# Rows normalised once into the table, roots for twelve batches inside the last attention steps, and the last batch in a PSUM bank of its own, in an audio tower kernel

## The chip, the core and the metric

The kernel runs as one program on one core of a Trainium2 chip. Its engines are TensorE (PE), VectorE (DVE), ScalarE (ACT), GpSimd (POOL) and SyncE (SP), which issues most of the DMA transfers. Each engine runs its own list of instructions in order and waits on semaphores for the others. The metric is the device time of one execution in microseconds (us), as a median of runs.

## What is computed

The reference, cut to its shape:

```python
h = conv_and_project(x)                       # 16 batches of 128 tokens, 256 features (float32)
h = h + attention(layernorm(h))               # 16 heads of 16, rotary halves, causal, @ Wc
n = layernorm(h).reshape(-1, 256)             # 2048 tokens
s = softmax(n @ router_w + router_b)          # 8 experts
G, idx = top_k(s.T, 512)                      # each expert takes its 512 best tokens
eo = relu(n[idx] @ w1 + b1) @ w2 + b2
y = zeros_like(n).at[idx].add(eo * G[..., None])
h = h + y
```

## The kernel before, in words

`resid` holds the features of the 16 batches (`NB`), 128 tokens on the partitions and 256 columns each. The kernel has four stages.

The first makes the features and the weights of attention. The second, **attention**, runs batches through `step(b, ...)`, of which each engine has its own version (L603 on PE, L880 on DVE, L1298 on ACT); step `b` scores batch `b`, finishes batch `b−1`'s values and adds batch `b−2` to `resid` (`add_attention`, L870). On DVE it begins with `divide(b−2)` (L861) and ends with `stats(b−2)` (L778), the statistics for the second normalisation. The values of a batch, their transposition (`yn_t`) and their output projection (`out_proj`) all use the PSUM bank `tail`, so `values(b)` (L561) waits until batch `b−1` was added (`h2_ready`). Probabilities are split into a high half (ACT, `high_p`) and a low half (`low_p`, L367) in float16. The low halves of batches 0 to 14 and the first one of batch 15 are computed on POOL, the last on DVE. Step 15 is the last one.

The third stage is the **router**. Mean and variance come from `aggregate` (L784). The inverse root is Newton's method: `inverse_roots` (L349) takes 14 small dependent operations, `early_root` (L940) 11 fused ones. Roots of batches 0 to 13 are computed on DVE (`early_roots`, L874, from L1026), those of 14 and 15 (`LATE = 2`) on POOL (L1472). Then the batches go in eight groups of two through a pipeline: DVE normalises a group into one of two buffers `x2` (`norm2`, L1015), PE transposes it with four float32 products into `front` or `qk_ps` (`x2_t`, L586), ACT copies the high half (`high_x2T`, L1278), DVE subtracts for the low half (`low_x2T`, L1020), and PE multiplies by the router's weights as three products of float16 halves (`router`, L594), logits to `v_ps`. PE's order is `x2_t(g)`, `router(g−1)`; the middle groups run in loops (L668, L1039, L1380). POOL, once it has the roots, normalises all 16 batches a second time into `rows` (L1475 to L1477), the first 256 columns of the table of tokens; SP stores the table in DRAM (L423) when the rows and the scores (copied at L1097) are there.

Then DVE finds each expert's threshold in ten rounds (L1086): two comparisons of all scores with seven candidates (L1089), a count on PE (L686), a few small operations. PE fills each round with seven products that nobody reads (`keep_busy`, L676). Ranks and one-hot products give the list of tokens (`save_list`, L1160), and POOL gathers the rows of expert 0 from the table (`gather`, L1421), which waits for `table_in` and `list_saved`.

The fourth stage runs the eight **experts** and adds their output with indirect DMAs.

Of the kernel before, what the change touches and what calls it, by code (L numbers as in the profile page):

```python
# [55 lines left out]
LATE = 2  # L56
# [24 lines left out]
def build(nc, a, out, table):  # L81
    with ExitStack() as ctx:  # L82
# [11 lines left out]
        tail = ctx.enter_context(nc.psum_tensor("tail", [P, 512], F32))  # L94
        out_bank = [front, qk_ps, ring[1][:, 512:1024], ring[1][:, 0:512]]
# [62 lines left out]
        x2 = [sb(f"x2_{i}", [P, 2, C]) for i in range(2)]  # L158
# [96 lines left out]
        late_root = sem("late_root")  # L255
# [29 lines left out]
        rows_ready = sem("rows_ready")  # L285
# [97 lines left out]
        def _(sp):  # L383
# [37 lines left out]
            sp.wait_ge(rows_ready, 1)  # L421
# [19 lines left out]
        def _(pe):  # L441
# [119 lines left out]
            def values(b, p, half):  # L561
                pe.wait_ge(p_lo[half], at(b, 1))
                pe.wait_ge(v_lo, at(b, 1))
                pe.wait_ge(h2_ready, b)
                for n in range(8 * half, 8 * half + 8):
                    h = 8 * half + 2 * (n % 4) + n // 4 % 2
                    o = tail[:, 32 * h:32 * h + DH + 1]
# [5 lines left out]
            def yn_t(b):  # L573
                pe.wait_ge(yn_ready, at(b, 1))
                ynf = flat(yn[:, :, :])
                for k in range(CT):
                    x = tr(tail[:, k * P:(k + 1) * P], ynf[:, k * P:(k + 1) * P], ident[:, :])
                x.then_inc(ynT_ready, 1)

            def out_proj(b):  # L580
                pe.wait_ge(ynT_saved, at(b, 1))
                for k in range(CT):
                    x = mm(tail[:, C:2 * C], ynT[:, k, :], wc[:, k, :], start=k == 0, stop=k == CT - 1)
                x.then_inc(attn_ready, 1)

            def x2_t(g, p):  # L586

                pe.wait_ge(x2_ready, at(g, 1))
                pe.wait_ge(x2T_lo, at(g, -1))
                for i in range(2 * CT):  # L590
                    x = tr((front, qk_ps)[p][:, i * P:(i + 1) * P], flat(x2[p][:, :, :])[:, i * P:(i + 1) * P], ident[:, :])  # L591
                x.then_inc(x2T_ready, 1)

            def router(g, p):  # L594
                pe.wait_ge(x2T_hi, at(g, 1))
                pe.wait_ge(x2T_lo, at(g, 1))
                for b in range(2):
                    for n, (i, j, k) in enumerate(split_terms):
                        x = mm(v_ps[:, bass.ds((2 * g + b) * E, E)], x2T[p][:, i, b, k, :], wr_parts[:, j, k, :],
                               start=n == 0, stop=n == len(split_terms) - 1)  # L600
# [64 lines left out]
            pe.wait_ge(wr_lo, 1)  # L665
            x2_t(1, 1)
            router(0, 0)
            with pe.Fori(2, NB // 2 - 1, 2) as g:  # L668
                x2_t(g, 0)
                router(g - 1, 1)  # L670
                x2_t(g + 1, 1)
                router(g, 0)
            router(NB // 2 - 1, 1)
# [96 lines left out]
        def _(ve):  # L770
# [90 lines left out]
            def divide(b):  # L861
                ve.wait_ge(pv_done[1], at(b, 1))
                y = tail[:, :].rearrange("q (h d) -> q h d", h=H)
# [6 lines left out]
            def add_attention(b):  # L870
                ve.wait_ge(attn_ready, at(b, 1))
                tt(feat(b), tail[:, C:2 * C], feat(b), ALU.add).then_inc(h2_ready, 1)  # L872

            def early_roots():  # L874

                ve.wait_ge(s_stats2, NB - LATE)
                aggregate(range(NB - LATE), s_root, 1)
                inverse_roots(ve, s_root, 1, slice(0, NB - LATE))
# [136 lines left out]
            def norm2(g, p):  # L1015
                ve.wait_ge(x2T_ready, at(g, -1))
# [562 lines left out]
```

## Time and profile before

| | |
|---|---|
| median of three runs | 436.55 us (433.66 to 436.55) |
| profiled execution | 436.52 us, span 434.5 us |
| mean granted clock of PE | 0.954 of 2.4 GHz |
| PE busy | 390.1 us (90%) |
| DVE busy | 326.9 us (75%) |
| ACT busy | 235.9 us (54%) |
| POOL busy | 211.6 us (49%) |
| PE busy from 174 to 188 us | 7.53 of 14 us, granted clock 0.63 |
| PE busy from 188 to 200.9 us | 9.53 of 12.9 us, granted clock 0.58 |

All times inside the execution count from the start of its span. The attention stage ends shortly before 188 us, the router's groups run to about 201, the rounds to about 228, and the experts fill the rest from 248 on. A share of busy time is an average; the two last lines of the table show the stretch in which PE waits most.

### The profile page before, as it was taken

The numbers are of one execution on the slowest core, as the hardware profiler recorded it, in microseconds if no ns is written. First come the engines' busy times: TensorE is split into PE (matmuls) and PEld (weight loads), VectorE is DVE, ScalarE is ACT, GpSimd is POOL, SyncE is SP. The second block draws the span as 40 slices with busy tenths as digits, with TensorE's granted clock in tenths as the row PEclk, the third lists the DMA queues.
The fourth block names the chain that finished last, engine by engine and source line by source line (L and its number), as shares of the span: only waits on it lengthen the run. The fifth ranks groups of instructions, "written<-read, shape, count | busy, mean of one in ns | idle before, by whom it ended". The sixth has DMA issues, their size and how long they took to land.

```text
span 434.5 us, 10772 instructions
## 1 busy us (share of the span) xinstructions
PE 390.1 (90%) x4067; PEld 248.8 (57%) x4067; DVE 326.9 (75%) x741; ACT 235.9 (54%) x365; POOL 211.6 (49%) x162
## 2 busy tenths in 40 slices
PE   5988589999999998478888899999999999999992
PEld 3434256666666665354434358584858585758571
DVE  0877968998998996867888758686868787758531
ACT  2643456876876876225000094857576666757530
POOL 3200544355355365159700548485767567562422
PEclk9999879999999999666999999999999999999997
DMA  8925723353254460000140353828191929271413
GB/s 263 307 93 110 215 51 73 65 110 74 60 108 75 64 110 26 14 13 2 44 156 2 115 180 63 229 58 235 51 242 53 236 56 236 54 209 36 48 14 37
DMA packets 55608, 45.48 MB, mean 105 GB/s; under 512 B 35121, under 2 KB 51506, under 8 KB 54962
## 3 DMA queue, kind: packets, MB, share of 16 engines
q1 hardware_dynamic: 49426, 36.44, 30.9%
q0 software_dynamic: 6144, 8.52, 10.9%
q8 instruction: 25, 0.41, 0.4%
q14 instruction: 13, 0.11, 0.1%
HBM read 28.11 MB, written 8.45 MB: 84 GB/s over the span
## 4 chain that ended last, share of the span: by engine, by line
PE 42%; issue 5%; POOL 4%; DVE 4%; DMA 3%; ACT 1%; POOLq 0%; ACTq 0%; DVEq 0%
PE ring L725 19%; PE ring L744 9%; PE qk_ps L744 5%; PE front L744 5%; POOL rows L1476 3%; DMA token_rows<-rows 2%; PE front L591 1%; DMA got<-token_rows,token_of 1%; POOL got L1428 1%; PE v_ps L710 1%; PE tail L710 1%; DVE xwin L1189 0%; DVE x2T L1022 0%; ACT x2T L1231 0%; POOLq L82 0%
## 5 line engine op out<-in xcount | busy, mean ns | idle before, releaser
L372 POOL TENSOR_TENSOR ph<-pT,ph 128x1024 f16<-128x1024 f32 x31 | 65.6, 2136 | 85.3 <-ACT ph L1231 85.3
L725 PE MATMUL ring<-qkT,wh 128*128 128x512 f16 x384 | 85.2, 379 | 1.0 <-DVE qkT L1184 1.0
L1435 POOL DMA_INDIRECT out<-parts,token_of x32 | 68.4, 2138 | 34.4 <-DVE parts L1200 30.2
L1428 POOL DMA_INDIRECT got<-token_rows,token_of x32 | 42.1, 1316 | 69.0 <-DVE token_of L1162 32.9
L1392 ACT ACTIVATE xwin<-ring,b1e 128x512 f16<-128x512 f32 x64 | 44.0, 687 | 55.0 <-PE ring L725 51.2
L1189 DVE TENSOR_TENSOR xwin<-pT,xwin 128x512 f16<-128x512 f32 x64 | 44.1, 691 | 36.6 <-ACT pT L1397 36.1
L725 PEld LDWEIGHTS ring<-qkT,wh 128*128 128x128 f16 x384 | 37.0, 98 | 43.2 <-DVE qkT L1184 1.0
L1397 ACT ACTIVATE pT<-ring,b1e 128x512 f32<-128x512 f32 x64 | 43.5, 679 | 0.0
L744 PE MATMUL ring<-wh,xwin 128*128 128x256 f16 x384 | 43.2, 273 | 0.0
L1270 ACT ACTIVATE pT<-ring,lift 128x1024 f32<-128x1024 f32 x32 | 35.2, 1107 | 10.3 <-PE ring L528 10.3
L744 PEld LDWEIGHTS ring<-wh,xwin 128*128 128x128 f16 x384 | 37.6, 98 | 4.4
L847 DVE TENSOR_REDUCE front<-ring 128x8 f32<-128x1024 f32 x32 | 37.8, 1225 | 0.0
L921 DVE SCALAR_TENSOR_TENSOR wh<-stage,wh 128x1024 f16<-128x1024 f32 x28 | 33.9, 1212 | 0.0
L679 PE MATMUL ring<-pick,ones_bf 128*128 128x512 bf16 x135 | 33.0, 391 | 0.0
L1231 ACT ACTIVATE ph<-pT 128x1024 f16<-128x1024 f32 x32 | 32.0, 1054 | 0.0
L1290 ACT ACTIVATE wh<-stage 128x1024 f16<-128x1024 f32 x32 | 31.3, 1069 | 0.0
L501 PE MATMUL qk_ps<-wqkv,xT 128*128 128x512 f16 x96 | 28.6, 415 | 1.5 <-DVE wqkv L795 1.0
L1231 ACT ACTIVATE qkT<-v_ps 128x512 f16<-128x512 f32 x8 | 4.8, 597 | 40.4 <-PE v_ps L710 40.4
L568 PE MATMUL tail<-vv,ph 128*128 128x17 f16 x256 | 21.2, 172 | 3.5 <-DVE resid L872 2.7
L744 PE MATMUL front<-wh,xwin 128*128 128x256 f16 x192 | 22.6, 272 | 1.2 <-DVE token_of L1162 0.5
L568 PEld LDWEIGHTS tail<-vv,ph 128*128 128x128 f16 x256 | 20.1, 96 | 4.9 <-issue 4.1
L1476 POOL TENSOR_SCALAR rows<-resid,mv,rstd 128x256 f32<-128x256 f32 x16 | 22.4, 1410 | 0.1
(211 smaller groups left out, 770.9 us busy)
## 6 DMA issues: line engine op xcount, KB each, us to landing
stage<-in_w SPq DMA_DIRECT2D x16, 1024.0 KB, 7.3
stage<-in_wd SPq DMA_DIRECT2D x3, 1024.0 KB, 12.7
token_rows<-rows SPq DMA_DIRECT2D x1, 2112.0 KB, 9.7
out<-resid SPq DMA_DIRECT2D x16, 128.0 KB, 1.7
b<-in_b SPq DMA_DIRECT2D x1, 1024.0 KB, 20.4
later<-in_later SPq DMA_DIRECT2D x1, 777.0 KB, 18.2
xwin<-in_xwin SPq DMA_DIRECT2D x2, 384.0 KB, 9.8
early<-in_early SPq DMA_DIRECT2D x1, 644.0 KB, 14.9
```

The costliest lines, as they stand in the source:

```text
L372: e.tensor_tensor(ph[:, 1, h, :], pT[:, h, :], ph[:, 0, h, :], ALU.subtract).then_inc(p_lo[half], 1)
L568: mm(o, ph[:, 0, n, :], vv[p][:, 0, h, :], start=True, stop=False)
L725: x = mm(o, W1[p][i][:, k, f * P:(f + 1) * P], gT[j][:, k, :], start=n == 0, stop=n == len(split_terms) - 1)
L744: x = mm(o, hid[i][:, f, t * P:(t + 1) * P], W2[p][j][:, f, :], start=n == 0, stop=n == len(terms) - 1)
L847: ve.tensor_reduce(negmax[:, 8 * half:8 * half + 8], ring[half][:, :].rearrange("q (h k) -> q h k", h=8), AX.X, ALU.max, negate=True).then ...
L1189: tt(hid[1][:, f, :], relu[:, f % 4, :], hid[0][:, f, :], ALU.subtract).then_inc(hid_lo, 1)
L1231: return sc.activation(dst, src, ACT.Copy)
L1392: sc.activation(hid[0][:, f, :], h1, ACT.Relu, bias=bias, scale=1.0 / WSCALE).then_inc(hid_hi, 1)
L1397: sc.activation(relu[:, f % 4, :], h1, ACT.Relu, bias=bias, scale=1.0 / WSCALE).then_inc(relu_done, 1)
L1428: gp.indirect_dma_start(got[p][:, t, :], None, table, bass.IndirectOffsetOnAxis(ap=token_of[:, e, t:t + 1], axis=0)).then_inc(got_in[t], 16)
L1435: gp.indirect_dma_start(out_rows, bass.IndirectOffsetOnAxis(ap=token_of[:, e, t:t + 1], axis=0), contrib[:, t, :], None, compute_op=ALU.ad ...
L1476: x = gp.tensor_scalar(rows[:, b, 0:C], resid[:, b, :], mv[:, b, 0:1], rstd[:, b:b + 1], ALU.subtract, ALU.mult)
```

## The change

- **Rows.** `norm2` writes its result straight into `rows` and PE transposes from there; the buffers `x2` and POOL's sixteen normalisations go. SP waits for the last `x2_ready` in place of `rows_ready`.
- **Roots.** `LATE` is 4. DVE computes the roots of batches 0 to 11 in 11 operations: the aggregation and five operations between step 14 and step 15, six after step 15. The roots of batches 12 to 15 are computed on DVE too, after the addition of batch 15. POOL computes no roots for the second normalisation.
- **Low halves.** Both of batch 15 are computed on DVE.
- **Banks.** Batch 15's values, transposition and projection use `qk_ps`; groups are transposed into the two banks of `ring[0]`; logits go to `ring[1]`.
- **Order.** Groups come in the order 0, 1, 2, 6, 7, 3, 4, 5. PE issues `x2_t(0)` and `x2_t(1)` before batch 15's `yn_t`. DVE puts `norm2(0)` before the addition of batch 14. The three loops over groups are unrolled. The router's three products of halves stay as they were.

```diff
-LATE = 2
+LATE = 4
+GROUPS = [0, 1, 2, 6, 7, 3, 4, 5]
...
+        x2_bank = [ring[0][:, 0:512], ring[0][:, 512:1024]]
...
-            sp.wait_ge(rows_ready, 1)
+            sp.wait_ge(x2_ready, NB // 2)
...
-            def values(b, p, half):
+            def values(b, p, half, bank=tail):
                 pe.wait_ge(p_lo[half], at(b, 1))
                 pe.wait_ge(v_lo, at(b, 1))
-                pe.wait_ge(h2_ready, b)
+                if bank is tail:
+                    pe.wait_ge(h2_ready, b)
+                else:
+                    pe.wait_ge(rope_done, NB)
...
+            def x2_t(i):
+
+                pe.wait_ge(x2_ready, i + 1)
+                if i < 2:
+                    pe.wait_ge(exp_done[0], NB)
+                else:
+                    pe.wait_ge(x2T_lo, i - 1)
+                for b in range(2):
+                    for k in range(CT):
+                        n = CT * b + k
+                        x = tr(x2_bank[i % 2][:, n * P:(n + 1) * P], rows[:, 2 * GROUPS[i] + b, k * P:(k + 1) * P], ident[:, :])
                 x.then_inc(x2T_ready, 1)
...
-            values(NB - 1, 3, 0)
-            values(NB - 1, 3, 1)
-            yn_t(NB - 1)
-            x2_t(0, 0)
-            out_proj(NB - 1)
...
+            values(NB - 1, 3, 0, qk_ps)
+            values(NB - 1, 3, 1, qk_ps)
+            x2_t(0)
+            x2_t(1)
+            yn_t(NB - 1, qk_ps)
+            out_proj(NB - 1, qk_ps)
+            router(0)
+            for i in range(2, NB // 2):
+                x2_t(i)
+                router(i - 1)
+            router(NB // 2 - 1)
...
+            soon, last = slice(0, NB - LATE), slice(NB - LATE, NB)
             step(NB - 2, 2, has_front=False, has_next=False)
+            ve.wait_ge(s_stats2, NB - LATE)
+            aggregate(range(NB - LATE), s_root, 1)
+            for n in range(5):
+                root(n, soon, s_root, 1)
             step(NB - 1, 3, has_front=False, has_v=False, has_next=False)
...
+            for n in range(5, EARLY_OPS):
+                root(n, soon, s_root, 1)
+
+            def norm2(i):
+                for b in (2 * GROUPS[i], 2 * GROUPS[i] + 1):
+                    x = normalise(b, rows[:, b, 0:C])
+                x.then_inc(x2_ready, 1)
...
             divide(NB - 2)
-            early_roots()
+            low_p(ve, NB - 1, 0)
+            low_p(ve, NB - 1, 1)
+            ve.wait_ge(s_root, 1 + EARLY_OPS)
+            norm2(0)
             add_attention(NB - 2)
             stats(NB - 2, s_stats2)
-            low_p(ve, NB - 1, 1)
-            divide(NB - 1)
-            norm2(0, 0)
-            norm2(1, 1)
-            add_attention(NB - 1)
+            norm2(1)
+            divide(NB - 1, qk_ps)
+            low_x2T(0)
+            norm2(2)
+            low_x2T(1)
+            add_attention(NB - 1, qk_ps)
             stats(NB - 1, s_stats2)
...
+            for n in range(EARLY_OPS):
+                root(n, last, late_stats, 1)
+            ve.wait_ge(late_stats, 1 + EARLY_OPS)
+            for i in range(3, NB // 2):
+                norm2(i)
+                low_x2T(i - 1)
+            low_x2T(NB // 2 - 1)
...
+            save_x2T(0)
+            save_x2T(1)
+            save_ynT(NB - 1, qk_ps)
...
-            low_p(gp, NB - 1, 0)
-            gp.wait_ge(late_stats, 1)
-            inverse_roots(gp, late_root, 0, slice(NB - LATE, NB))
-
-            gp.wait_ge(s_root, ROOT_OPS + 1)
-            for b in range(NB):
-                x = gp.tensor_scalar(rows[:, b, 0:C], resid[:, b, :], mv[:, b, 0:1], rstd[:, b:b + 1],
-                                     ALU.subtract, ALU.mult)
-            x.then_inc(rows_ready, 1)
             gp.wait_ge(table_in, 16)
```

## Rows read from the trace of the kernel before

**Rows 1.** The chain that ended last, from the table's transfer to the gather (start us, us, what).

```profile
214.89 9.71 DMA token_rows<-rows
224.60 13.52 issue
238.12 1.40 POOL got L1428
```

**Rows 2.** Timeline of DVE (start us, us, engine, line, operation, idle before and releaser).

```profile
164.38 0.41 DVE L782 BATCH_NORM_STATS2 st<-resid 128x6 f32<-128x256 f32 x1
...
166.62 0.42 DVE L867 TENSOR_TENSOR yn<-tail,rden 128x256 f32<-128x256 f32 x1
...
174.36 1.02 DVE L787 BATCH_NORM_AGGREGATE mv<-st 128x2 f32<-128x6 f32 x14
175.42 1.42 DVE L353 TENSOR_SCALAR var<-mv 128x14 f32<-128x14 f32 x1
...
179.37 0.17 DVE L364 TENSOR_TENSOR rstd<-rstd,newton 128x14 f32<-128x14 f32 x1
...
180.45 1.20 DVE L372 TENSOR_TENSOR ph<-pT,ph 128x1024 f16<-128x1024 f32 x1
182.56 0.26 DVE L864 RECIPROCAL rden<-tail 128x16 f32<-128x16 f32 x1 [0.91 <-PE tail L570]
...
183.19 1.37 DVE L803 TENSOR_SCALAR x<-resid,mv,rstd 128x256 f32<-128x256 f32 x4
186.82 0.42 DVE L872 TENSOR_TENSOR resid<-tail,resid 128x256 f32<-128x256 f32 x1 [2.26 <-PE tail L583]
...
194.84 0.69 DVE L1022 TENSOR_TENSOR x2T<-front,x2T 128x512 f16<-128x512 f32 x1 [0.39 <-ACT x2T L1231]
...
200.93 0.29 DVE L1064 SCALAR_TENSOR_TENSOR lg<-v_ps,later 128x128 f32<-128x128 f32 x1 [0.38 <-PE v_ps L599]
...
237.07 0.16 DVE L1162 CAST token_of<-front 128x4 uint32<-128x4 f32 x1 [0.65 <-PE front L698]
```

**Rows 3.** Timeline of PE.

```profile
184.88 1.90 PE L583 MATMUL tail<-later,ynT 128*128 128x256 f32 x4
186.59 0.63 PE L591 MATMUL qk_ps<-early,x 128*128 128x128 f32 x4
...
192.99 1.11 PE L591 MATMUL front<-early,x 128*128 128x128 f32 x4 [0.26 <-issue]
...
195.84 0.48 PE L599 MATMUL v_ps<-wr_parts,x2T 128*128 128x8 f16 x12 [0.22 <-issue]
196.56 1.11 PE L591 MATMUL front<-early,x 128*128 128x128 f32 x4 [0.24 <-DVE x L803]
...
200.43 0.46 PE L599 MATMUL v_ps<-wr_parts,x2T 128*128 128x8 f16 x12 [0.58 <-DVE x2T L1022]
200.76 3.11 PE L679 MATMUL ring<-pick,ones_bf 128*128 128x512 bf16 x7
...
204.57 1.67 PE L679 MATMUL ring<-pick,ones_bf 128*128 128x512 bf16 x7
...
207.19 1.67 PE L679 MATMUL ring<-pick,ones_bf 128*128 128x512 bf16 x7
```

**Rows 4.** Timeline of ACT.

```profile
173.55 2.00 ACT L1231 ACTIVATE ph<-pT 128x1024 f16<-128x1024 f32 x2
```

**Rows 5.** Timeline of POOL.

```profile
174.68 2.13 POOL L372 TENSOR_TENSOR ph<-pT,ph 128x1024 f16<-128x1024 f32 x1 [3.19 <-ACT ph L1231]
```

**Rows 6.** Stretches: length, busy us (instructions) of each engine, granted clock, DMA share, GB/s.

```profile
176.00:177.00 1.00, 1.00 (x4) 0.70 (x4) 0.97 (x2) 0.00 (x0) 0.81 (x1) 0.70 0.00 0
202.00:204.00 2.00, 1.89 (x6) 0.47 (x5) 1.65 (x5) 2.00 (x3) 2.00 (x3) 0.57 0.00 0
```

**Rows 7.** Groups by line from 192.4 to 215 us, the sixteen rows on POOL running.

```profile
L1089 DVE TENSOR_TENSOR reach<-lg,cand 128x560 bf16<-128x560 f32 (+1 forms) x10 | 6.5, 690 | 0.0
```

**Rows 8.** The same groups from 215 to 226 us, POOL idle.

```profile
L1089 DVE TENSOR_TENSOR reach<-lg,cand 128x560 bf16<-128x560 f32 (+1 forms) x10 | 5.8, 621 | 0.0
```

More of the change, by code:

```diff
@@ L157, in build @@
         ynT = sb("ynT", [P, CT, P])
-        x2 = [sb(f"x2_{i}", [P, 2, C]) for i in range(2)]
         x2T = [sb(f"x2T{i}", [P, 2, 2, CT, P], F16) for i in range(2)]
@@ L571, in values, with yn_t @@
                 x.then_inc(pv_done[half], 1)
-            def yn_t(b):
+            def yn_t(b, bank=tail):
                 pe.wait_ge(yn_ready, at(b, 1))
@@ L576, in yn_t, with out_proj @@
                 for k in range(CT):
-                    x = tr(tail[:, k * P:(k + 1) * P], ynf[:, k * P:(k + 1) * P], ident[:, :])
+                    x = tr(bank[:, k * P:(k + 1) * P], ynf[:, k * P:(k + 1) * P], ident[:, :])
                 x.then_inc(ynT_ready, 1)
-            def out_proj(b):
+            def out_proj(b, bank=tail):
                 pe.wait_ge(ynT_saved, at(b, 1))
                 for k in range(CT):
-                    x = mm(tail[:, C:2 * C], ynT[:, k, :], wc[:, k, :], start=k == 0, stop=k == CT - 1)
+                    x = mm(bank[:, C:2 * C], ynT[:, k, :], wc[:, k, :], start=k == 0, stop=k == CT - 1)
@@ L597, in router @@
+            def router(i):
+                pe.wait_ge(x2T_hi, i + 1)
+                pe.wait_ge(x2T_lo, i + 1)
+                if i == 0:
+                    pe.wait_ge(exp_done[1], NB)
+                    pe.wait_ge(wr_lo, 1)
                 for b in range(2):
-                    for n, (i, j, k) in enumerate(split_terms):
-                        x = mm(v_ps[:, bass.ds((2 * g + b) * E, E)], x2T[p][:, i, b, k, :], wr_parts[:, j, k, :],
-                               start=n == 0, stop=n == len(split_terms) - 1)
+                    o = ring[1][:, (2 * GROUPS[i] + b) * E:(2 * GROUPS[i] + b + 1) * E]
+                    for n, (h, j, k) in enumerate(split_terms):
+                        x = mm(o, x2T[i % 2][:, h, b, k, :], wr_parts[:, j, k, :], start=n == 0, stop=n == len(split_terms) - 1)
@@ L859, in split_max, with divide @@
                    mst[:, :].rearrange("q (s c) -> q s c", s=2)[:, :, 0:H], ALU.subtract).then_inc(mst_ready, 1)
-            def divide(b):
+            def divide(b, bank=tail):
                 ve.wait_ge(pv_done[1], at(b, 1))
-                y = tail[:, :].rearrange("q (h d) -> q h d", h=H)
+                y = bank[:, :].rearrange("q (h d) -> q h d", h=H)
                 ve.reciprocal(rden[:, :], y[:, :, DH]).then_inc(s_rden, 1)
@@ L868, in divide, with add_attention, root @@
                    ALU.mult).then_inc(yn_ready, 1)
-            def add_attention(b):
+            def add_attention(b, bank=tail):
                 ve.wait_ge(attn_ready, at(b, 1))
[L872 to L878, printed above, removed]
+                tt(feat(b), bank[:, C:2 * C], feat(b), ALU.add).then_inc(h2_ready, 1)
+            def root(n, cols, done, first):
+                v, y, t = var[:, cols], rstd[:, cols], newton[:, cols]
+                ve.wait_ge(done, first + n)
+                if n == 0:
+                    x = ts(v, mv[:, cols, 1], EPS, None, ALU.add)
+                elif n == 1:
+                    x = ts(y.bitcast(I32), v.bitcast(I32), -0.5, SEED, ALU.mult, ALU.add)
+                elif n % 3 == 2:
+                    x = tt(t, y, y, ALU.mult)
+                elif n % 3 == 0:
+                    x = ve.scalar_tensor_tensor(t, t, -0.5, v, ALU.mult, ALU.mult)
+                else:
+                    x = ve.scalar_tensor_tensor(y, t, 1.5, y, ALU.add, ALU.mult)
+                x.then_inc(done, 1)
             def step(b, r, has_front=True, has_v=True, has_out=True, has_next=True, has_conv=False, has_root=False):
@@ L1062, in _ @@
             ve.wait_ge(logits_ready, NB // 2)
[L1063 removed]
+            lgs = ring[1][:, 0:NB * E].rearrange("p (b e) -> p b e", e=E)
             chain(ve.scalar_tensor_tensor(lg[:, :, :], lgs, 1.0 / WSCALE, rb[:, :].unsqueeze(1).to_broadcast([P, NB, E]),
@@ L1376, in _ @@
             save_ynT(NB - 2)
-            save_ynT(NB - 1)
-            high_x2T(0, 0)
-            high_x2T(1, 1)
-            with sc.Fori(2, NB // 2 - 1, 2) as g:
-                high_x2T(g, 0)
-                high_x2T(g + 1, 1)
+            save_x2T(0)
+            save_x2T(1)
+            save_ynT(NB - 1, qk_ps)
+            for i in range(2, NB // 2):
+                save_x2T(i)
             sc.wait_ge(logits_shifted, 1)
```

58 lines of the change are left out of this document (11 added, 47 removed).

## The prediction

> **What bounds the kernel now.** I read the chain of waits first. It puts the table's transfer on the path, with POOL's sixteen normalised rows ahead of it: started at 214.89, landed at 224.60, then 13.52 us of "issue" before the first gather at 238.12 [rows 1]. That gap is the clue. The gather also needs the list of tokens, and DVE wrote it at 237.07 to 237.23 [rows 2]; 0.9 us later the gather ran. So the table had 13.5 us to spare, the view blamed the wrong releaser, and the path runs through DVE: logits read at 200.93, ten rounds of threshold search, ranking, list, gather. Whatever brings 200.93 forward moves everything behind it by as much. Making rows earlier is, by itself, worth nothing.
>
> Then I read the timelines of DVE, PE, ACT and POOL from 164 to 201 us. The last attention batches leave a thin chain with much waiting. Batch 14's attention is added only after fourteen roots on DVE. They wait first for the 2.13 us low half on POOL: the first root operation, 1.42 us on 14 columns beside that POOL operation, against 0.17 for a later one [rows 2, 5]. Batch 15 cannot use the bank `tail` until that addition, so its values end at 182.5, and its own addition comes at 186.82 after 2.26 us of waiting [rows 2]. PE's granted clock fell from full (2.4 GHz) to half (1.2 GHz) at about 176.4 (the 0.70 of that stretch is a mixture) [rows 6]. Four transpositions took 0.63 us at 186.59, so it was full then, and 1.11 at 192.99, half again [rows 3]; it came back at about 203.7, from the 0.57 of the last stretch [rows 6].
>
> **The parts, costed.** Times are on the clock of the profiled execution (436.52 us, with a span of 434.5; it lies on the median of 436.55).
>
> *Roots between the steps.* Between step 14 and step 15 DVE now does 12 aggregations and five root operations. Fourteen aggregations took 1.06 us to the next instruction, so 12 are 0.9; thirteen root operations filled 176.84 to 179.54, 0.21 each, so five are 1.05 [rows 2]. DVE idled from 164.79 to about 166.33 there (0.29 before the product at 166.62, for the reciprocal) [rows 2], so 1.95 − 1.55 = 0.4 us falls on step 15 and on everything behind it. The bounds are 0 and 0.6. Six more root operations, 1.25 us, follow step 15 and lie in DVE's wait for batch 14's values, which before lasted until just ahead of 174.36: nothing. If that cover went, they would cost their 1.25.
>
> *Both low halves on DVE.* ACT delivered the two high halves by 175.55 [rows 4], now 175.95. Two low halves on DVE at 1.14 each (1.20 recorded) [rows 2] are done at 177.35, against 181.65 before. POOL's 2.13 goes. `norm2(0)` takes 0.70 (half of the 1.37 for four normalisations [rows 2]), till 178.05. Behind the high halves ACT copies batch 14's transposed values (some 0.35), and PE projects it in 1.7 to 1.9 [rows 3], till 178.1; addition, statistics and `norm2(1)`, 0.45 + 0.5 + 0.7, run to 179.7.
>
> *A bank of its own.* Batch 15's values need neither `tail` nor the addition. They start on PE at 178.1; two halves of 0.9 (the wait between low half and reciprocal [rows 2]), partly overlapping, end at 179.6. The division starts at 179.7, not 182.56: 2.9 us earlier. But PE now puts both `x2_t(0)` and `x2_t(1)` ahead of `yn_t(15)`: 2 × 1.11 at half clock [rows 3], so 179.6 to 181.8, of which 0.9 lies beside the division. `yn_t` 0.7, ACT's copy 0.45, the projection 1.90 less its overlap [rows 3] (1.75) follow: addition at 184.7. PE is busier from 176 on than it was, so its full clock could return before the 186.6 of before [rows 3]; I take 0.2 for that. 184.5 against 186.82 leaves 2.3.
>
> *Late roots.* After the addition DVE has 0.45 for it, 0.5 of statistics, 0.4 for four aggregations and eleven root operations, 2.3, all serial: `norm2(3)` starts at 188.15. Before, POOL's roots lay beside DVE's work on earlier groups and the pipeline never waited for them. Now groups 0 to 2 are all the cover there is; they end at 186.5 on PE, which then idles for about 2.4 us.
>
> *The group pipeline.* `x2_t(3)` starts at 188.15 + 0.75 = 188.9. Five groups remain, in the same order. Before, two groups took 196.56 − 192.99 = 3.57: transposition 1.11, ACT 0.7, DVE 0.7, router 0.48 and the gaps [rows 2, 3]. The low half ended at 195.53 and the router started at 195.84; the next transposition started 0.24 after the router. Unrolled, with fixed addresses, a handoff should be nearer to the 0.04 from the last router's end to DVE's read of the logits [rows 2, 3]; as an estimate I take 0.15 off the first gap and nearly all of the second: 3.57 − 0.15 − 0.22 = 3.2. Two such cycles and one chain through transposition, ACT, DVE and router, 3.2: 9.6 us. The logits stand at 188.9 + 9.6 = 198.5, against 200.89. Gain 2.4. With the old gaps kept it is 1.6.
>
> *Rounds.* With POOL's rows gone the first rounds run unhindered. Ten comparisons took 6.5 us beside POOL and 5.8 without [rows 7, 8]: gain 0.7, for the half of the rounds that were beside it. The Trainium skill (SBUF — State Buffer, section "Who interferes with whom") says that a Vector instruction with two SBUF inputs and a GpSimd instruction that reads SBUF exclude each other, the second one waiting for the whole first. By it each of the ten comparisons could have waited up to one row of POOL, 1.4 to 1.5 us, some 15 us at most. The root operation of 1.42 agrees with it, the comparisons show a twentieth, so the row's 0.7 goes into the sum.
>
> *Clock in the first rounds.* Before, PE's first seven keep-busy products took 3.11 us at half clock and the next seven 1.67 at full [rows 3]; the clock came back at 203.7, 2.9 us after they began [rows 3, 6]. That just fitted round 0: the count and its handoff took the 0.7 between 203.87 and 204.57. Now PE rests before the pipeline and begins these products at 198.3, and if the clock returns only after round 0, round 1's batch takes up to 1.44 more and DVE waits for the count. Bounds 0 and 1.44; I take 0.7.
>
> *The table.* Its transfer moves from 214.9 to about 203, still far ahead of the list, and rows cost DVE the same normalisation that it did before into a buffer. Only the destination differs. Worth nothing. Its wait on SP has only batches' stores ahead of it, long released. The router's arithmetic stays the three half-precision products of before; another bank for its output costs nothing.
>
> Sum: −2.4 − 0.7 + 0.7 = −2.4, so 436.5 − 2.4 = 434.1.
>
> **The rivals.**
>
> A: PE's clock stays full. PE is denser from 176 to 186; if it is at full clock from about 180, and through the groups, four transpositions take 0.63 [rows 3] and not 1.11, a cycle about 2.7, the projection less. That is 0.7 more ahead of the addition, 1.2 in the pipeline, and the 0.7 of round 1 is not lost: 436.5 − 2.4 − 2.6 = 431.5. Against it: dense alternation of transpositions and routers from 190 to 200 never brought the clock back [rows 3, 6], and a rest of 2.4 us precedes it now.
>
> B: The serial roots eat it. Old gaps kept (0.8), the full 1.44 in round 1 (0.7 more) and 0.6 of delay at step 15 (0.2 more) leave 436.5 − 0.7 = 435.8. The rows allow it, for each alone is likely enough.
>
> C, the other sign: the half clock lasts through the rounds. At half clock seven products take 3.11 and the count at least its 0.7, some 4.0 us, against 2.62 from one batch to the next beside POOL [rows 3] and less without it; each such round costs some 1.5. The gains of 3.1 are gone after two such rounds; from five on (7.5 − 3.1 = 4.4) the kernel is 1% slower; with six it is at 436.5 + 9 − 3.1 = 442.4. For it: PE rests 2.4 us shortly before. Against: before, too, the clock was at half in the pipeline, and it came back after seven products.
>
> D: the table was on the path, as the chain claims. Then the gather moves by the transfer's 12 us, to 424.5. The 0.9 us between list and gather speaks against it.
>
> **How the numbers follow.** Forecast 0.58, A 0.23, B 0.12, C 0.05, D 0.02. The forecast's own range is 432.5 to 435.2, from the bounds of the clock term and the gaps. Down to A (431.4) and up to B with a little (436.2) holds some 8 in 10 or more. One per cent is 4.4 us, about what a measurement can tell here (the three runs span 2.9). Faster by over 1% needs 432.1: A and D, 0.25. Slower is C, 0.05. Within 1%: 0.70.
>
> **What would show it.** Right: `divide(15)` near 179.7; the addition of batch 15 near 184.5; a PE rest of 2 us or more before the fourth group; the read of the logits near 198.5; comparisons at the mean of [rows 8] in all rounds; the gather still 0.9 after the list. Wrong: if the logits come at 200 or later, the roots cost more than costed; if they come at 197, the clock did it; if round 1 shows no PE wait, the 0.7 of the clock is void; if the gather moved by more than the logits, the table had mattered.

## The result, and the profile after

The changed kernel took 429.14 us as a median of four runs (427.79 to 431.89), against 435.57 for the kernel before in the same comparison (433.66 to 436.55): a ratio of 0.988, 95% interval 0.984 to 0.992. So the forecast of 434.1, with a range from 431.4, was too high. The first experiment measured the same two kernels again, over 12 and 35 runs: 431.44 against 435.11, a ratio of 0.992 (0.989 to 0.995). The two intervals overlap. The medians differ by 6.4 us in the first comparison and by 3.7 in the second, which has more runs and is the better founded (0.992 of 435.11 is 3.4 us less). The profiled execution after the change took 431.89 us, the longest of the four, with a mean granted clock of 0.951; the other three had 0.964 to 0.968.

The timeline of DVE after the change, with the lines that answer to [rows 2] (start us, us, engine, line, operation, idle before):

```profile
174.11 0.26 DVE L869 RECIPROCAL rden<-tail 128x16 f32<-128x16 f32 x1 [1.02 <-PE tail L572]
...
179.81 0.24 DVE L869 RECIPROCAL rden<-qk_ps 128x16 f32<-128x16 f32 x1
...
182.82 0.43 DVE L877 TENSOR_TENSOR resid<-qk_ps,resid 128x256 f32<-128x256 f32 x1
...
186.46 0.73 DVE L808 TENSOR_SCALAR rows<-resid,mv,rstd 128x256 f32<-128x256 f32 x2
...
196.72 0.29 DVE L1084 SCALAR_TENSOR_TENSOR lg<-ring,later 128x128 f32<-128x128 f32 x1 [0.54 <-PE ring L610]
...
232.14 0.16 DVE L1182 CAST token_of<-front 128x4 uint32<-128x4 f32 x1 [0.65 <-PE front L703]
```

The timeline of PE, which answers to [rows 3]:

```profile
176.26 2.00 PE L585 MATMUL tail<-later,ynT 128*128 128x256 f32 x4 [0.94 <-ACT ynT L1251]
...
179.38 1.26 PE L598 MATMUL ring<-early,rows 128*128 128x128 f32 x8
...
181.65 1.13 PE L585 MATMUL qk_ps<-later,ynT 128*128 128x256 f32 x4 [0.65 <-ACT ynT L1251]
...
187.25 1.12 PE L598 MATMUL ring<-early,rows 128*128 128x128 f32 x4 [3.41 <-DVE rows L808]
...
190.42 1.12 PE L598 MATMUL ring<-early,rows 128*128 128x128 f32 x4
...
196.22 0.47 PE L610 MATMUL ring<-wr_parts,x2T 128*128 128x8 f16 x12 [1.20 <-DVE x2T L1045]
196.92 2.77 PE L684 MATMUL ring<-pick,ones_bf 128*128 128x512 bf16 x6 [0.24 <-issue]
...
200.40 1.67 PE L684 MATMUL ring<-pick,ones_bf 128*128 128x512 bf16 x7
```

And four stretches (length, busy us of PE, PEld, DVE, ACT and POOL, granted clock, DMA share, GB/s), which answer to [rows 6]:

```profile
176.00:177.00 1.00, 0.74 (x2) 0.65 (x3) 1.00 (x2) 0.21 (x1) 0.00 (x0) 0.69 0.00 0
179.00:180.00 1.00, 1.00 (x24) 1.00 (x22) 1.00 (x4) 0.00 (x0) 0.00 (x0) 0.61 0.37 129
186.00:187.00 1.00, 0.00 (x0) 0.00 (x0) 0.89 (x5) 0.00 (x0) 0.00 (x0) 0.81 0.00 0
200.00:201.00 1.00, 1.00 (x19) 0.69 (x16) 0.76 (x5) 1.00 (x2) 0.00 (x0) 0.87 0.00 0
```

Batch 15's division starts at 179.81 (forecast 179.7), against 182.56 [rows 2]. Its addition comes at 182.82, and there the forecast, 184.5, is off: the clock came back at about 179.8, from the 0.61 of that stretch, so the projection took 1.13 us and not the 1.90 of [rows 3]. The late roots lie serial as costed, 3.64 us from the addition to `norm2(3)` at 186.46 (costed 3.65), and PE rests until 187.25. The clock falls again at 186.6. Two groups take 190.42 − 187.25 = 3.17 us (forecast 3.2, before 3.57). The logits are read at 196.72, not 198.5. Round 1's keep-busy products, at 200.40, already take 1.67 us: the clock was back just in time.

The comparisons after the change (groups by line, 198.9 to 210.8 us) show the value of [rows 8], and the chain has the same false releaser as [rows 1]:

```profile
L1109 DVE TENSOR_TENSOR reach<-lg,cand 128x560 bf16<-128x560 f32 (+1 forms) x10 | 5.8, 622 | 0.0
```

```profile
200.47 9.40 DMA token_rows<-rows
209.87 23.34 issue
233.20 1.35 POOL got L1447
```

The transfer moved forward by 14.4 us, the list by 4.9 (237.07 to 232.14), the gather by 4.9. The gather keeps its distance from the list, so the table was not on the path.

### The profile page after: what moved, and what is told of

It reads as the page before. It is cut to its first block, busy times and chain, and to the rows that moved or that the text cites. A ratio compares the mean times of both kernels' runs of the same rounds, so it can differ in the third digit from the quotient of the medians.

```text
span 429.9 us, 10683 instructions
## 1 busy us (share of the span) xinstructions
PE 387.3 (90%) x4061; PEld 248.7 (58%) x4067; DVE 326.5 (76%) x750; ACT 235.8 (55%) x365; POOL 184.3 (43%) x131
## 4 chain that ended last, share of the span: by engine, by line
PE 42%; issue 7%; DVE 4%; DMA 3%; ACT 2%; POOL 1%; POOLq 0%; ACTq 0%; DVEq 0%; SPq 0%
PE ring L730 19%; PE ring L749 9%; PE qk_ps L749 5%; PE front L749 5%; DMA token_rows<-rows 2%; PE ring L598 1%; DMA got<-token_rows,token_of 1%; DVE x2T L1045 1%; DVE rows L808 1%; POOL got L1447 1%; PE v_ps L715 1%; ACT x2T L1251 1%; PE tail L715 1%; DVE xwin L1209 0%; PE tail L585 0%
## 5 line engine op out<-in xcount | busy, mean ns | idle before, releaser
L371 POOL TENSOR_TENSOR ph<-pT,ph 128x1024 f16<-128x1024 f32 x30 | 63.5, 2137 | 83.9 <-ACT ph L1251 83.9
L684 PE MATMUL ring<-pick,ones_bf 128*128 128x512 bf16 x129 | 32.1, 390 | 0.5 <-issue 0.2
L749 PE MATMUL front<-wh,xwin 128*128 128x256 f16 x192 | 22.6, 272 | 1.2 <-DVE token_of L1182 0.5
L749 PE MATMUL qk_ps<-wh,xwin 128*128 128x256 f16 x192 | 22.3, 273 | 0.0
L749 PEld LDWEIGHTS front<-wh,xwin 128*128 128x128 f16 x192 | 18.2, 98 | 5.2 <-ACT xwin L1411 1.5
L684 PEld LDWEIGHTS ring<-pick,ones_bf 128*128 128x128 bf16 x135 | 12.6, 99 | 13.3 <-issue 1.4
## 6 DMA issues: line engine op xcount, KB each, us to landing
stage<-in_wd SPq DMA_DIRECT2D x3, 1024.0 KB, 10.2
```

Source lines behind the costliest of these rows:

```text
L371: e.tensor_tensor(ph[:, 1, h, :], pT[:, h, :], ph[:, 0, h, :], ALU.subtract).then_inc(p_lo[half], 1)
L684: mm(ring[0][:, 0:512], ones_bf[:, :], flat(pick[:, :, :])[:, 0:512], start=True, stop=True)
L749: x = mm(o, hid[i][:, f, t * P:(t + 1) * P], W2[p][j][:, f, :], start=n == 0, stop=n == len(terms) - 1)
```

## Experiments

One thing must be known to read them. Each profile is one execution, and the executions of one kernel differ by up to 6 us. The traces show where: batch 14's reciprocal, which lies ahead of nearly all that was changed, came between 169.99 and 174.54 us in fourteen profiles, with different stretches of half clock before 66 us. So I compare **stretches** from that reciprocal on, and take whole times only from medians. The columns run between the starts of five operations on DVE: the reciprocal of batch 14, that of batch 15, the addition of batch 15, the read of the logits, and the list of expert 0.

Two limits must be kept in mind. First, the aggregation and the five root operations between the steps lie ahead of the first of these events. From the statistics of batch 12 (164.38 in [rows 2], 164.55 after the change) to batch 14's reciprocal it is 9.35 us before and 9.56 after, so 0.2 us must be added to each row that has them. Second, PE's clock within the stretches is not the same in all profiles. It fell at 172.3 to 178.2 us. In the kernel before and its variants, in the changed kernel and in three of its variants (both fillers, and natural order with POOL's roots) it came back for a time before or in the first groups. In the other five (`tail`, early roots undone, a low half on POOL, rows on POOL, natural order with DVE's roots) it stayed at half until the rounds.

| profile | batch 14 to 15 | to addition 15 | to the logits | to the list | sum | median and ratio to before |
|---|---|---|---|---|---|---|
| before | 8.83 | 4.26 | 14.11 | 36.14 | 63.3 | 435.11, in the later comparisons 434.4 |
| forecast | 5.6 | 4.8 | 14.0 | 36.1 | 60.5 | |
| after | 5.70 | 3.01 | 13.90 | 35.42 | 58.0 | 0.988 |
| after, again | 5.76 | 4.59 | 13.46 | 35.74 | 59.6 | 431.44, 0.992 (0.989 to 0.995) |
| before, loops unrolled | 8.83 | 4.27 | 13.82 | 36.14 | 63.1 | 435.03, 1.001 (0.998 to 1.005) |
| before, rows once | 8.84 | 4.27 | 13.36 | 35.54 | 62.0 | 434.25, 0.997 (0.994 to 1.000) |
| before, filler | 8.83 | 3.07 | 13.95 | 36.23 | 62.1 | 433.52, 0.998 (0.995 to 1.002) |
| batch 15 in `tail` | 5.87 | 4.83 | 13.90 | 35.35 | 60.0 | 431.48, 0.996 (0.991 to 1.001) |
| early roots undone | 8.19 | 4.32 | 13.90 | 35.55 | 62.0 | 433.56, 0.999 (0.995 to 1.002) |
| a low half on POOL | 6.22 | 4.32 | 13.90 | 35.56 | 60.0 | 431.32, 0.992 (0.989 to 0.995) |
| rows on POOL again | 5.76 | 4.60 | 14.38 | 36.27 | 61.0 | 432.99, 0.997 (0.992 to 1.002) |
| filler once | 5.77 | 4.60 | 12.98 | 35.36 | 58.7 | 429.60, 0.989 (0.985 to 0.994) |
| filler in all groups | 5.77 | 4.60 | 12.68 | 35.37 | 58.4 | 428.20, 0.987 (0.982 to 0.992) |
| natural order, POOL roots | 5.77 | 4.59 | 11.17 | 35.56 | 57.1 | 428.09, 0.984 (0.981 to 0.988) |
| natural order, DVE roots | 5.33 | 4.31 | 12.14 | 35.82 | 57.6 | 429.70, 0.988 (0.984 to 0.992) |

### The changed kernel again

No edit.

> The changed kernel once more, unedited. Its first profile was 4.6 us shorter than that of before, its median 6.4 us. Theory spread: the first profile met half clock on TensorE around 40 to 64 us, which cost it 1.4 us against the later end of attention, and the true gain lies near 6; a second profile should reach the last attention step (the reciprocal of batch 14) up to 1.5 us earlier than 174.1 and have a span near 428. Rival: the true gain is the profile's 4.6 and the median was luck; then the median comes at 431 or more. Both expect the stretch from batch 14's reciprocal to the read of the logits to last 22.6 us as in the first profile.

The reciprocal came at 172.14, and the median at 431.44 fits the rival better: the first four runs lay at the low end of the kernel's spread. In this profile PE's clock stayed at half through the transposition of the first two groups and batch 15's projection. The timeline of PE shows it, against 1.26 and 1.13 us in the first profile:

```profile
177.48 1.95 PE L598 MATMUL ring<-early,rows 128*128 128x128 f32 x8
...
180.38 2.07 PE L585 MATMUL qk_ps<-later,ynT 128*128 128x256 f32 x4 [0.53 <-ACT ynT L1251]
...
199.75 2.33 PE L684 MATMUL ring<-pick,ones_bf 128*128 128x512 bf16 x7
```

The same program needs 1.6 us more here from the division of batch 15 to its addition, made by the clock alone: it came back at 184.0 here and at 179.8 there, which is 11.9 and 5.7 us behind batch 14's reciprocal. The third line is round 1's batch, 2.33 against 1.67; the rounds lasted 24.17 us, not 23.85. The prediction's clock terms are thus a spread within one kernel, not a difference between two. The expected 22.6 us to the logits became 23.8. The groups went the other way: 13.46 us from the addition to the logits against 13.90, since the clock was up until 187.4 here and the fourth group's transposition took 0.67 us instead of 1.12.

The mean granted clock of whole executions shows how far this goes. The twelve runs lie between 428.19 us at 0.967 and 434.14 us at 0.938. The kernel before never had more than 0.959 in 61 runs; the changed one had 0.964 or more in six of its sixteen. No trace shows where in the fast executions the clock was up.

### Loops unrolled, then rows written once

The loops over groups on PE, DVE and ACT alike:

```diff
-            with pe.Fori(2, NB // 2 - 1, 2) as g:
+            for g in range(2, NB // 2 - 1, 2):
```

> The kernel before with only the three loops over router groups unrolled, fixed addresses. By the prediction's step on the group pipeline a cycle of two groups falls from 3.57 to about 3.2 us, so the logits come 0.8 to 0.9 us earlier and the time falls by as much. Rival (the gaps were not the loops): cycle stays at 3.57, no change.

And in the second kernel, on DVE and POOL, also:

```diff
-                normalise(2 * g, x2[p][:, 0, :])
+                normalise(2 * g, rows[:, 2 * g, 0:C])
...
-            for b in range(NB):
-                x = gp.tensor_scalar(rows[:, b, 0:C], resid[:, b, :], mv[:, b, 0:1], rstd[:, b:b + 1],
```

> The kernel before, loops unrolled, and the normalised rows written once: DVE into the table's rows, POOL's sixteen normalisations gone. Against before_unrolled the prediction's step on the rounds expects 0.7 us (ten comparisons 5.8 instead of 6.5 us) and nothing from the table's earlier transfer. The rival that the table was on the path expects the gather, and the time, some 10 us earlier. The rule of exclusive use of the shared port would allow more than 0.7: up to several us if each normalisation on DVE was also held up.

Unrolling alone did nothing that the median shows (1.001), and 0.3 us in the stretch to the logits, none of it behind the third group. The waits of the groups moved to DVE's normalisations, which POOL's rows held up (PE waited 0.49 us at one group in this trace). The third group's transposition started at 186.84 and the last router ended at 197.98, 11.14 us, as in the kernel before (189.72 to 200.89, 11.17). With POOL's rows gone as well it is 188.19 to 198.86, 10.67. So the 0.4 per cycle that the prediction gave to fixed addresses needed both edits. From addition to logits the two together gave 0.75 us and the rounds 0.6: 1.3 to 1.4 us by the stretches, and the medians agree within their intervals. The rival of the table on the path is dead: the transfer moved, the time did not follow. In this kernel's profile the gather's recorded releaser is the list itself:

```profile
235.58 1.28 POOL L1428 DMA_INDIRECT got<-token_rows,token_of  x1 [44.68 <-DVE token_of L1162]
```

### Filler in the kernel before

`fill(n)` issues n products of 128x512 into `ring[0]`, which nobody reads.

```diff
             out_proj(NB - 2)
+            pe.wait_ge(exp_done[0], NB)
+            fill(5)
             values(NB - 1, 3, 0)
+            fill(2)
             values(NB - 1, 3, 1)
+            fill(2)
```

> The kernel before with nine products that nobody reads (128x512, into a free bank) in TensorE's waits between the projection of batch 14 and the transposition of batch 15; nothing else moved. If dense work is what brings the clock back (theory clock), TensorE returns to full clock near 180 instead of 186.6, the transposition of batch 15, the first groups and its projection take about 0.44, 0.63 and 1.13 us instead of 0.69, 1.11 and 1.90, and the logits come 1 to 1.5 us earlier. Rival (order of the work alone made the gain, the clock only followed): no change, or slower by up to 0.5 us for the products in the way.

PE was at half clock from 173.4 to 180.0, 6.7 us, against 10.2 in the kernel before (10.1 in each of its two variants above); the projection of batch 15 took 1.12 us, and from the division to the addition it was 3.07 instead of 4.26. So with nine more products the clock came back 3.4 us sooner after its fall, and that is worth 1.2 us there. One profile shows it; the mean clock of whole executions points the same way, with a median of 0.957 in the ten runs against 0.950 in the 35 of the kernel before. The groups did not hold it: the clock fell at 186.9. In the median it is −1.6 us, with an interval that includes no change.

### Batch 15 back in `tail`, and the roots back behind batch 14

The bank undone, here and likewise in `yn_t`, `out_proj`, `divide`, `add_attention` and `save_ynT`:

```diff
-            values(NB - 1, 3, 0, qk_ps)
+            values(NB - 1, 3, 0)
```

> The changed kernel with the last batch put back into the bank tail: its values wait for the addition of batch 14. In the changed kernel that addition ends at 178.73 and the values start right behind the projection at 178.1, so by the waits alone the undoing costs 0.6 us. Theory clock adds: the rest of 0.5 us that TensorE gets may keep the clock from returning at 179.8; then the two transpositions and the projection run at half clock and it costs about 2 us in all. Rival, the prediction's own words (bank worth 2.9 us): it costs about 2.5 us with the clock unchanged.

The roots, away from between step 14 and step 15:

```diff
-            aggregate(range(NB - LATE), s_root, 1)
...
             divide(NB - 2)
+            aggregate(range(NB - LATE), s_root, 1)
+            for n in range(EARLY_OPS):
+                root(n, soon, s_root, 1)
             low_p(ve, NB - 1, 0)
```

> The changed kernel with all roots of batches 0 to 11 back between the division of batch 14 and the low halves of batch 15, where the kernel before had them (its bank, its low halves on DVE and the late roots stay as changed). Theory (roots in the way made the old wait): aggregation 0.9 and eleven operations 2.3 us lie serial there, so the two reciprocals of batches 14 and 15 stand 8.5 to 9 us apart instead of 5.7, while 0.4 us comes back at the last step; net 2.5 to 3 us slower than the changed kernel. Rival (the bank made the gain): the reciprocals stay within 6.5 us, since the values of batch 15 no longer wait for the addition.

The timelines of DVE, the reciprocals of batches 14 and 15, first with the bank undone, then with the roots undone:

```profile
174.54 0.26 DVE L869 RECIPROCAL rden<-tail 128x16 f32<-128x16 f32 x1 [1.02 <-PE tail L572]
...
180.41 0.26 DVE L869 RECIPROCAL rden<-tail 128x16 f32<-128x16 f32 x1 [0.46 <-PE tail L572]
```

```profile
170.73 0.26 DVE L869 RECIPROCAL rden<-tail 128x16 f32<-128x16 f32 x1 [1.90 <-PE tail L572]
...
178.92 0.24 DVE L869 RECIPROCAL rden<-qk_ps 128x16 f32<-128x16 f32 x1
```

5.87 us apart without the bank of its own, 8.19 without the moved roots, 5.70 to 5.76 with both, 8.83 before. So of the gain of 3.1 us in this stretch 2.4 to 2.5 go with the roots, which no longer stand between the division of batch 14 and the low halves of batch 15.

The bank looks like 0.1 to 0.2 here, but its profile had an advantage: the projection of batch 14 ran at full clock (1.13 us instead of 2.00). The last run below ran the same instructions up to this point, with the bank of its own, and its projection took 1.13 us too:

```profile
173.06 0.26 DVE L869 RECIPROCAL rden<-tail 128x16 f32<-128x16 f32 x1 [1.02 <-PE tail L572]
...
178.39 0.24 DVE L869 RECIPROCAL rden<-qk_ps 128x16 f32<-128x16 f32 x1
```

5.33 us with the bank, 5.87 without: at equal clock it is worth 0.5, near the 0.6 that was expected by the waits. The run of the roots lost 2.1 us in the median against the changed kernel's 431.44 (two comparisons, so roughly), less than the 2.5 to 3 expected.

### One low half on POOL

```diff
             divide(NB - 2)
-            low_p(ve, NB - 1, 0)
...
+            low_p(gp, NB - 1, 0)
```

> The changed kernel with the first low half of batch 15 back on POOL. If the two engines ran side by side both halves would be done 0.2 us earlier than the 2.36 us that DVE needs for both, and nothing would change. If a DVE operation with two inputs in SBUF waits for POOL's reading one (what the Trainium skill says on the SBUF page, SBUF — State Buffer, section Who interferes with whom), DVE's half starts only when POOL's 2.13 us are over and the reciprocal of batch 15 comes about 1.0 us later.

POOL's half and, of the same profile, DVE's:

```profile
172.21 2.12 POOL L371 TENSOR_TENSOR ph<-pT,ph 128x1024 f16<-128x1024 f32 x1 [3.42 <-ACT ph L1250]
```

```profile
173.11 2.30 DVE L371 TENSOR_TENSOR ph<-pT,ph 128x1024 f16<-128x1024 f32 x1 [1.14 <-ACT ph L1250]
```

POOL worked from 172.21 to 174.33. DVE's operation, alone 1.20 us, is recorded from 173.11 with 2.30, and its end is POOL's end plus about 1.1. It waited for the whole rest of POOL's operation, so two such operations do exclude each other here. The Trainium skill (SBUF — State Buffer, "Who interferes with whom") says so, and this trace agrees. Both halves were done 4.15 us after batch 14's reciprocal (175.41), against 3.27 in the changed kernel (177.38): 0.9 later. Waits behind it took up a part, so batch 15's reciprocal came only 0.5 us later, where 1.0 was expected, its addition 0.2 later, and the median did not move.

### Sixteen rows on POOL beside the rounds

```diff
+            gp.wait_ge(late_stats, 1 + EARLY_OPS)
+            for b in range(NB):
+                gp.tensor_scalar(xwin[:, b * C:(b + 1) * C], resid[:, b, :], mv[:, b, 0:1], rstd[:, b:b + 1],
+                                 ALU.subtract, ALU.mult)
             gp.wait_ge(table_in, 16)
```

> The changed kernel with sixteen normalisations on POOL, into a buffer that nobody reads then, starting when the late roots are done: the same load beside DVE as in the kernel before. The prediction's step: the comparisons beside them take 6.5 us per ten instead of 5.8, the time rises by 0.7 us, plus some 0.1 to 0.3 for normalisations on DVE that wait. Rival: these operations never cost anything on the path (0), since DVE waits for the count in each round anyway.

The comparisons, groups by line from 199 to 211 us:

```profile
L1109 DVE TENSOR_TENSOR reach<-lg,cand 128x560 bf16<-128x560 f32 (+1 forms) x10 | 6.5, 692 | 0.0
```

6.5 us for ten, as [rows 7] and not [rows 8]. The rounds lasted 24.69 us against 23.85 and 24.17, and the groups 0.5 more than the 13.90 of the first profile: 1.0 to 1.3 us in all. The groups' share is in the prediction too, but under another name: its 0.4 per cycle of two groups, which it gave to fixed addresses.

### Filler in the changed kernel

Products of 128x512 into `v_ps`, which is free there; the single ones only in the second of the two kernels:

```diff
             for i in range(2, NB // 2):
                 x2_t(i)
+                fill(1)
                 router(i - 1)
+                if i == 2:
+                    fill(13)
```

> The changed kernel with thirteen products that nobody reads in TensorE's rest of 3.4 us ahead of the fourth group. Theory clock: the clock does not fall at 186.6, the transpositions of the last five groups begin at 0.63 us instead of 1.12, a cycle of two groups takes 2.7 instead of 3.17, and the logits come 1.2 us earlier. Rival: the router stretch is too thin to hold the clock, it falls one stretch later, and the gain is 0 to 0.6 us.

> As the run with thirteen products, and one more behind each group's transposition, so that TensorE has less rest between groups. Theory clock: full clock through the router stretch and into the rounds, logits 1.2 us or more earlier than in the changed kernel. Rival: at half clock each extra product takes 0.43 us on the path and the kernel is 0.5 to 1.5 us slower than the changed one.

PE's timeline in the second kernel, the fourth, the fifth and the last group's transposition and the last router:

```profile
187.57 0.60 PE L598 MATMUL ring<-early,rows 128*128 128x128 f32 x4
...
188.58 0.66 PE L598 MATMUL ring<-early,rows 128*128 128x128 f32 x4
...
192.94 0.66 PE L598 MATMUL ring<-early,rows 128*128 128x128 f32 x4
...
195.10 0.46 PE L610 MATMUL ring<-wr_parts,x2T 128*128 128x8 f16 x12 [1.00 <-DVE x2T L1052]
```

0.60 to 0.66 us each instead of 1.12: the clock was up from 184.9 to 195.1. From the fourth group's start to the last router's end it took 7.99 us, and 8.48 with thirteen products only, where the clock fell at 189.4, before the last group. The changed kernel took 9.44 in its first profile and 8.98 in its second, whose fourth group still had the full clock. In the stretch to the logits the thirteen products gained 0.9 or 0.5 us and the nineteen 1.2 or 0.8, against the first or the second profile. The forecast was 1.2, and 1.2 or more, so the thirteen products fell short: the clock fell again within the groups, as their rival said. The medians (429.60 and 428.20 against 431.44) point the same way, and so does the mean clock, with a median of 0.978 in the four runs with nineteen products against 0.952 in the changed kernel's twelve. That the single products would lie in the way and cost 0.5 us or more is out.

### Groups in natural order

The first kernel, its last two lines on POOL; the second keeps the eleven operations on DVE, three, three and five of them between `norm2(4)` and `norm2(6)`.

```diff
-GROUPS = [0, 1, 2, 6, 7, 3, 4, 5]
+GROUPS = [0, 1, 2, 3, 4, 5, 6, 7]
...
             add_attention(NB - 1, qk_ps)
+            norm2(3)
             stats(NB - 1, s_stats2)
             aggregate(range(NB - LATE, NB), late_stats, 1)
-            for n in range(EARLY_OPS):
-                root(n, last, late_stats, 1)
...
+            gp.wait_ge(late_stats, 1)
+            inverse_roots(gp, late_root, 0, slice(NB - LATE, NB))
```

> The changed kernel with groups in natural order, so that groups 3, 4 and 5, whose roots are long done, come ahead of 6 and 7, and the late roots back on POOL beside them. Theory (the serial late roots leave TensorE resting 3 us): the fourth group's transposition starts at 184.0 instead of 187.25 on the first profile's clock, the rest is gone, and the logits come 2.5 to 3.5 us earlier, more if the clock now stays up. Rival: DVE becomes the bound (five normalised groups, six low halves, statistics: 8.5 us from 183.3) and the gain is 1.5 us or less.

> As the run before it, but with the late roots on DVE, in three pieces between the groups that need none of them. DVE then has 10.8 us of work from the addition of batch 15 to the last low half, without idle time, against 13.2 with idle time in the changed kernel: logits 1.5 to 2.4 us earlier than in the changed kernel, and 1 us or more later than with the roots on POOL. Rival: DVE's operations hide in its own waits for ACT, and the two orders give the same time.

DVE's timeline with the roots on POOL: `norm2(3)` right behind the addition, and the first group that needs late roots:

```profile
181.61 0.42 DVE L878 TENSOR_TENSOR resid<-qk_ps,resid 128x256 f32<-128x256 f32 x1 [1.32 <-PE qk_ps L586]
181.95 0.73 DVE L809 TENSOR_SCALAR rows<-resid,mv,rstd 128x256 f32<-128x256 f32 x2
...
187.62 0.73 DVE L809 TENSOR_SCALAR rows<-resid,mv,rstd 128x256 f32<-128x256 f32 x2 [0.66 <-POOL rstd L364]
...
192.78 0.29 DVE L1086 SCALAR_TENSOR_TENSOR lg<-ring,later 128x128 f32<-128x128 f32 x1 [0.53 <-PE ring L611]
```

PE's rest of 2.9 to 3.4 us ahead of the fourth group is gone, what is left is 0.8 at group 6, and the addition-to-logits stretch goes from 13.46 or 13.90 to 11.17 us, 2.3 to 2.7 us, where 2.5 to 3.5 were expected. The median is 428.09, ratio 0.984, against the changed kernel's 0.988 and 0.992: 1.1 us below its first median and 3.4 below its second. With the roots in pieces on DVE the stretch is 12.14, 1.0 more. But the two profiles had different clocks. PE was at half clock through all groups with DVE's roots, while it was at full from 183.2 to 186.8 with POOL's, as the same group, the fifth, shows, first with DVE's roots and then with POOL's:

```profile
186.05 1.11 PE L598 MATMUL ring<-early,rows 128*128 128x128 f32 x4
```

```profile
184.95 0.66 PE L599 MATMUL ring<-early,rows 128*128 128x128 f32 x4
```

At like clocks the natural order with DVE's roots gained 1.8 us (12.14 against 13.90, half clock in the groups in both) and with POOL's 2.3 (11.17 against 13.46, full clock at their start in both). So I estimate that POOL's roots are worth some 0.5 of the 1.0, and the rest is the clock. The medians, 428.09 and 429.70 over four runs each that do not overlap, bear out that POOL's are the better ones. DVE did not become a hard bound: with POOL's roots it still waited 0.66 us for them.

## Why the prediction was wrong

The measured 429.14 lay below the range. By the longer comparison the change saves 3.4 to 3.7 us, where 2.4 was forecast; the direction was right.

The step that failed is the one on PE's clock: its mechanism was named, its size was wrong. The prediction took 0.2 us for an earlier return of PE's full clock ahead of batch 15's addition, and a loss of 0.7 in the first rounds. The trace after the change shows 1.6 to 1.8 us for the first (3.01 us from division to addition, against 4.59 at half clock and 4.8 forecast) and nothing for the second. Together that is the 2.5 us by which the stretches fell short of the forecast (58.0 against 60.5). The rest, from the profiled 431.89 to the median of 429.14, goes with a higher mean clock (0.951 against 0.964 to 0.968) in the other three runs, but no trace shows those, so its cause stays open. By its own steps:

- **The path (right).** The chain's claim about POOL's rows and the table was false. The gather and the list both moved by 4.9 us, the table by 14.4, and writing rows once in the kernel before left the gather 1.1 us behind the list.
- **Roots between the steps (right, but 0.2 and not 0.4).** The reciprocal of batch 14 in the first profile came at 174.11, forecast 174.13; since that time shifts by 4 us between executions, the exact hit is luck. Aligned at batch 12's statistics, the aggregation and the five operations delay it by 0.2 us. The 12 aggregations took 0.88 and the gaps 0.21 per root operation as costed. Undoing the step cost 2.4 us in the stretch behind it.
- **A bank of its own (right sum, wrong owner).** The division came 2.75 us earlier, 2.9 forecast. The prediction gave this to the bank; the runs give it to the moved roots. From batch 14's division to batch 15's, 3.1 us were saved; without the moved roots 0.6. Without the bank it was 3.0, but at full clock, where with the bank it was 3.5.
- **Clock ahead of the addition (the step that failed).** The prediction took 0.2 us. The addition came 1.7 us ahead of its forecast in the first profile; in the second the clock came back only behind it and gave nothing. At half clock the stretch took 4.3 to 4.6 us, where 5.0 were costed, so that term was too high as well. Rival A (full clock through) happened in part: up before the addition, down again in the groups.
- **Late roots (right).** 3.64 us against 3.65, and a rest of 2.9 to 3.4 us on PE, forecast 2.4. Rival B's reason (they eat gain) holds: the natural order got it back.
- **The group pipeline (right size, cause incomplete).** 3.17 us a cycle, 3.2 forecast. It took unrolling and POOL's silence together; unrolling alone gave nothing in the cycles. What POOL's rows cost the groups is thus in the sum, under the name of fixed addresses.
- **Rounds (right).** 5.8 us for ten, as forecast. The prediction calls the root operation of 1.42 us in agreement with the rule on two SBUF inputs. That is a misreading: the operation (L353) takes one tensor and a constant, so that rule does not speak of it, although the trace has it end at 176.84, just behind POOL's 176.81. The pair that does fit came in the experiment with a low half on POOL.
- **Clock in the first rounds (mis-sized).** Taken at +0.7. Measured: 0 in the first profile, 0.3 in the second.
- **The base.** The sum was made against 436.52, one execution; 35 later runs put the kernel before at 435.11. That is 1.4 us of error before any step is counted.

So on the second profile the sum is near: 59.6 us against 60.5 forecast from reciprocal to list. The difference is again mostly the clock: 0.5 in the groups, of which the fourth still ran at full clock, and 0.4 in the rounds, which lost 0.3 and not 0.7. I had priced the clock as a small mean (0.2 and 0.7) though the rows gave it two levels. A low end with the clock up in the projection stretch (1.4 more: 4.59 against 3.01, less the 0.2) and in the groups (1.2, rival A), no loss in round 1 (0.7) and the lower base (1.4) stands at 434.1 − 4.7 = 429.4: the range should have reached there. Rival C (half clock through the rounds) showed in no run: the clock was back before round 1 ended in all fourteen profiles, at the latest at 203.7.

## What to carry to other kernels

When executions differ by more than the gain, align two traces at an event ahead of the change and compare stretches behind it; then an edit's 0.5 us can be seen under a spread of 6, as long as the granted clock in the stretch is the same in both. If a stage waits alternately on PE and on others, price it at both levels of PE's clock and let the range hold both. And before giving a gain to one of several edits that remove a wait, ask which of them is still late when the others are undone.

## What the runs showed that I had not expected

- The moment of the clock's return is not set by the program: identical instructions had it back 5.7 and 11.9 us behind batch 14's reciprocal. In five of the ten profiles of the changed kernel and its variants it did not come back before the rounds, some 24 to 27 us after it had fallen.
- Thirteen unread products in PE's rest were worth 0.5 to 0.9 us, nineteen 0.8 to 1.2: PE ran full until 4.4 and 7.5 us behind the fourth group's start. In the changed kernel the clock fell 0.6 us before that start in one profile and 0.5 behind it in the other.
- Two DVE operations with both inputs in SBUF behaved differently beside POOL: the low half of 1024 columns waited for POOL's whole operation (2.30 us instead of 1.20), while comparisons beside sixteen shorter ones lost 0.07 us each on average (690 against 621 ns).
